# Five-tap tokenizer convolution split by token parity, entry fill moved, first q/k parts on GpSimd

## The diff under test

The tokens of x are loaded and transposed with even and odd ones apart. For each batch three products over the even tokens (taps 0, 2, 4), two over the odd (taps 1, 3) and three over sums of neighbours (with summed weights) replace ten products; the even outputs are the first plus the second, the odd outputs the third less the second and less the first shifted by one. GpSimd makes the sums of tokens, ScalarE copies the even part, VectorE adds and subtracts the parts and adds the bias, ScalarE clips each parity. The next batch's transposes stand ahead of the third group of products.

At the entry to the periods 20 constant products are put ahead of the first scores, and the 5 at step 0 of batch 0 are taken out. For batches 1 to 7 the first parts of q and k are cast by GpSimd from `qf`, in place of ScalarE.

```diff
-FILL_ROWS = 12
+FILL_ROWS, FILL_ENTRY = 12, 20
...
-        xT = sb("xT", [P, 2, T])
+        xT = sb("xT", [P, 2, 2, T // 2 + 1])
+        x_sum = sb("x_sum", [P, 2, T // 2])
+        W_sum = sb("W_sum", [P, 2, P])
+        even_part = sb("even_part", [P, 2, H2 + 1])
+        both_parts = sb("both_parts", [P, 2, H2])
+        h_raw = sb("h_raw", [P, 2, 2, H2])
...
+            def load_x(u, batch):
+
+                for q in range(2):
+                    sp.dma_start(x_sb[0:XR, u, 3 * q:3 * q + 3, :],
+                                 batch.rearrange("(t p q) f -> q p t f", p=XR, q=2)[q]).then_inc(s_xin[u], 16)
+
             for u in range(2):
-                sp.dma_start(x_sb[0:XR, u], x[u].rearrange("(t p) f -> p t f", p=XR)).then_inc(s_xin[u], 16)
+                load_x(u, x[u])
...
-                for part, ready, before in ((0, s_p1, 4 * fb - 2), (1, s_p2, 2 * fb - 2), (2, s_p3, 2 * fb - 2)):
+                for part, ready, before in ((0, s_p1, 2 * fb - 2), (1, s_p2, 2 * fb - 2), (2, s_p3, 2 * fb - 2)):
...
+            def x_sums(b):
+
+                u = b % 2
+                pool.wait_ge(s_xT, b + 1)
+                if b == 0:
+                    pool.wait_ge(s_pad, 1)
+                if b >= 2:
+                    pool.wait_ge(s_conv, 3 * (b - 1))
+                nc.gpsimd.tensor_tensor(x_sum[:, u, :], xT[:, u, 1, 0:T // 2], xT[:, u, 0, 1:T // 2 + 1], ALU.add
+                                        ).then_inc(s_x_sum, 1)
+
+            x_sums(0)
+            x_sums(1)
...
+            for b in range(2, B):
+                x_sums(b)
...
+                        parts_free(pool, w, 0, fb)
+                        nc.gpsimd.tensor_copy(parts[:, w, 0, 0:N], qf[:, w, :]).then_inc(s_p1, 1)
+                        pool.wait_ge(s_p1, 2 * (fb - 1) + w + 1)
...
-            def columns(p, u, first):
-                pe.wait_ge(s_xin[u], 16 * (p + 1))
-                if not first:
-                    pe.wait_ge(s_xT, 2 * p + u - 1)
+            def conv_bank(b, part):
+                n = 2 + 3 * (b % 2) + part
+                return pair[n // 2][:, n % 2, :]
+
+            def columns(b):
+                u = b % 2
+                pe.wait_ge(s_xin[u], 32 * (b // 2 + 1))
+                if b:
+                    pe.wait_ge(s_xT, b)
                 for t in range(NT):
-                    last = nc.tensor.transpose(pair[u][:, t // 3, XR * (t % 3):XR * (t % 3 + 1)],
+                    last = nc.tensor.transpose(pair[0][:, t // 3, XR * (t % 3):XR * (t % 3 + 1)],
                                                x_sb[0:XR, u, t, :], ident[0:XR, 0:XR])
                 last.then_inc(s_xps, 1)
 
-            def convolution(p, u, first):
-                pe.wait_ge(s_xT, 2 * p + u + 1)
-                if not first:
-                    pe.wait_ge(s_h, 2 * p + u - 1)
-                for f in range(2):
-                    for c in range(TAPS):
-                        last = mm(pair[2 + u][:, f, 0:H2], W_cols[:, c, :], xT[:, u, H2 * f + c:H2 * f + c + H2],
-                                  c == 0, c == TAPS - 1)
+            def even_taps(b):
+
+                pe.wait_ge(s_xT, b + 1)
+                if b == 0:
+                    pe.wait_ge(s_pad, 1)
+                if b >= 2:
+                    pe.wait_ge(s_even, b - 1)
+                for c in range(3):
+                    last = mm(conv_bank(b, 0)[:, 0:H2 + 1], W_cols[:, 2 * c, :], xT[:, b % 2, 0, c:c + H2 + 1], c == 0, c == 2)
                 last.then_inc(s_conv, 1)
 
-            for u in range(2):
-                columns(0, u, True)
-                convolution(0, u, True)
-            with pe.Fori(1, B // 2) as p:
-                for u in range(2):
-                    columns(p, u, False)
-                for u in range(2):
-                    convolution(p, u, False)
-            pe.wait_ge(s_xT, B)
-            pe.wait_ge(s_h, B)
+            def odd_taps(b):
+
+                if b >= 2:
+                    pe.wait_ge(s_raw, 3 * (b - 2) + 2)
+                for c in range(2):
+                    last = mm(conv_bank(b, 1)[:, 0:H2], W_cols[:, 2 * c + 1, :], xT[:, b % 2, 1, c:c + H2], c == 0, c == 1)
+                last.then_inc(s_conv, 1)
+
+            def summed_taps(b):
+
+                pe.wait_ge(s_x_sum, b + 1)
+                if b == 0:
+                    pe.wait_ge(s_wsum, 1)
+                if b >= 2:
+                    pe.wait_ge(s_raw, 3 * (b - 1))
+                for c in range(3):
+                    weight = W_sum[:, c, :] if c < 2 else W_cols[:, 4, :]
+                    last = mm(conv_bank(b, 2)[:, 0:H2], weight, x_sum[:, b % 2, c:c + H2], c == 0, c == 2)
+                last.then_inc(s_conv, 1)
+
+            columns(0)
+            for b in range(B):
+                even_taps(b)
+                odd_taps(b)
+                if b < B - 1:
+                    columns(b + 1)
+                summed_taps(b)
+            pe.wait_ge(s_raw, 3 * (B - 1))
...
-                if b < 0:
+                if b < 0 or (b, j) == (0, 0):
...
+                    pe.wait_ge(s_f_qf, 2)
+                    constants(FILL_ENTRY, pair[2][:, 0, :])
...
-            def tok(p, first):
-                for u in range(2):
-                    act.wait_ge(s_xps, 2 * p + u + 1)
-                    if not first:
-                        act.wait_ge(s_conv, 2 * p + u - 1)
-                    nc.scalar.activation(halves(xT[:, u, :]), pair[u][:, :, 0:T // 2], ACT.Copy).then_inc(s_xT, 1)
-                if first:
-                    act.wait_ge(s_w_bias, 16)
-                for u in range(2):
-                    act.wait_ge(s_conv, 2 * p + u + 1)
-                    nc.scalar.activation(halves(hT[:, 2 * p + u, 0:N]), pair[2 + u][:, :, 0:H2], ACT.Relu,
-                                         bias=vec[:, 0:1]).then_inc(s_h, 1)
-
-            tok(0, True)
-            with act.Fori(1, B // 2) as p:
-                tok(p, False)
+            def x_columns(b):
+                act.wait_ge(s_xps, b + 1)
+                if b >= 2:
+                    act.wait_ge(s_conv, 3 * (b - 1))
+                nc.scalar.activation(xT[:, b % 2, :, 0:T // 2], pair[0][:, :, 0:T // 2], ACT.Copy).then_inc(s_xT, 1)
+
+            def even_copy(b):
+                n = 2 + 3 * (b % 2)
+                act.wait_ge(s_conv, 3 * b + 1)
+                if b >= 2:
+                    act.wait_ge(s_raw, 3 * (b - 2) + 2)
+                nc.scalar.activation(even_part[:, b % 2, :], pair[n // 2][:, n % 2, 0:H2 + 1], ACT.Copy).then_inc(s_even, 1)
+
+            def activated(b, parity):
+                act.wait_ge(s_raw, 3 * b + (1, 3)[parity])
+                nc.scalar.activation(hT[:, b, 0:N].rearrange("p (m q) -> p q m", q=2)[:, parity, :],
+                                     h_raw[:, b % 2, parity, :], ACT.Relu).then_inc(s_h, 1)
+
+            x_columns(0)
+            for b in range(B):
+                even_copy(b)
+                if b:
+                    activated(b - 1, 1)
+                if b < B - 1:
+                    x_columns(b + 1)
+                activated(b, 0)
+            activated(B - 1, 1)
...
-                    parts_free(act, 0, 0, fb)
-                    nc.scalar.activation(parts[:, 0, 0, tokens], product, ACT.Identity, bias=q2b_s[:], scale=SCALE
-                                         ).then_inc(s_p1, 1)
...
-                    parts_free(act, 1, 0, fb)
-                    nc.scalar.activation(parts[:, 1, 0, tokens], product, ACT.Identity, bias=qkvb[:, 1, :]
...
-            with dve.Fori(0, B // 2) as p:
-                for u in range(2):
-                    dve.wait_ge(s_h, 2 * p + u + 1)
-                    for f in range(2):
-                        nc.vector.bn_stats(stats[:, 2 * p + u, f, :], hT[:, 2 * p + u, H2 * f:H2 * (f + 1)]
-                                           ).then_inc(s_bst, 1)
+            dve.wait_ge(s_wc, 2)
+            nc.vector.tensor_tensor(W_sum[:], W_cols[:, 0:4:2, :], W_cols[:, 1:4:2, :], ALU.add).then_inc(s_wsum, 1)
+
+            def batch_stats(b):
+                for q in range(2):
+                    dve.wait_ge(s_h, 2 * b + q + 1)
+                    nc.vector.bn_stats(stats[:, b, q, :], hT[:, b, 0:N].rearrange("p (m q) -> p q m", q=2)[:, q, :]
+                                       ).then_inc(s_bst, 1)
+
+            def conv_outputs(b):
+
+                u = b % 2
+                n = 2 + 3 * u
+                odd = pair[(n + 1) // 2][:, (n + 1) % 2, 0:H2]
+                summed = pair[(n + 2) // 2][:, (n + 2) % 2, 0:H2]
+                dve.wait_ge(s_even, b + 1)
+                dve.wait_ge(s_conv, 3 * b + 2)
+                if b >= 2:
+                    dve.wait_ge(s_h, 2 * (b - 1))
+                nc.vector.scalar_tensor_tensor(h_raw[:, u, 0, :], odd, vec[:, 0:1], even_part[:, u, 0:H2], ALU.add, ALU.add
+                                               ).then_inc(s_raw, 1)
```

(21 more changed lines are left out.)

## The computation

```python
# x: (8, 750, 128), all float32
xc = concatenate([x[:, i:i + 746, :] for i in range(5)], axis=-1)
h = relu(einsum('btf,of->bto', xc, W) + b)          # tokenizer: five taps over time
h = gamma * (h - mean) * rsqrt(var + 1e-5) + beta   # mean, var over batch and time
h = h + attention(layernorm(h))                     # one head, 746 keys
h = h + topk_attention(layernorm(h))                # 8 heads of width 16, the 16 best of 746 keys per query
```

## The kernel as it stood

| | |
|---|---|
| median of 3 runs | 1252.52 us (1250.86 to 1253.61) |
| profiled execution | 1251.73 us, span 1250.0 us |
| TensorE (PE) busy | 1150.2 us (92%) |
| VectorE (DVE) busy | 1120.7 us (90%) |
| ScalarE (ACT) busy | 982.7 us (79%) |
| GpSimd (POOL) busy | 314.9 us (25%) |

### Profiler output for the unedited kernel

One profiled execution on the slowest core, in us unless ns is written; L12 is line 12 of the kernel. 1 busy time (PEld: TensorE's weight loads), 2 busy tenths in 40 slices (PEclk: granted clock), 3 DMA queues, 4 the chain that ended last, 5 costly groups with the idle time before them and its releaser, 6 DMA issues. The chain is left out here.

```text
span 1250.0 us, 35882 instructions
## 1 busy us (share of the span) xinstructions
PE 1150.2 (92%) x13483; PEld 864.1 (69%) x13483; DVE 1120.7 (90%) x1932; ACT 982.7 (79%) x2039; POOL 314.9 (25%) x716
## 2 busy tenths in 40 slices
PE   7977899989999999999999999999999999988897
PEld 4656577767677767777677767777677767666666
DVE  1135899999999999999999999999999999999995
ACT  2234688888888888988888888888888888866775
POOL 1013112441225121441226122431235122311001
PEclk9999899999999999999999999999999999989999
DMA  3100100110001100110001100100011000100000
GB/s 87 40 0 10 56 14 21 40 40 18 14 21 59 33 18 15 58 33 21 20 14 56 33 21 20 56 27 21 21 33 44 26 21 21 59 28 16 21 21 26
DMA packets 36935, 37.58 MB, mean 30 GB/s; under 512 B 5214, under 2 KB 36638, under 8 KB 36766
## 3 DMA queue, kind: packets, MB, share of 16 engines
q1 hardware_dynamic: 36766, 35.31, 9.0%
HBM read 22.51 MB, written 12.49 MB: 28 GB/s over the span
## 5 line engine op out<-in xcount | busy, mean ns | idle before, releaser
L703 PE MATMUL pair<-stack 98*128 98x128 bf16 (+1 forms) x3072 | 463.6, 247 | 43.4 <-ACT pen L1219 33.0
L703 PEld LDWEIGHTS pair<-stack 98*128 98x128 bf16 (+1 forms) x3072 | 272.1, 98 | 234.3 <-ACT pen L1219 99.8
L1219 ACT ACTIVATE pen<-pair,top_b 128x746 bf16<-128x746 f32 x384 | 339.7, 885 | 117.2 <-DVE top_b L1377 112.6
L1364 DVE MAX8 top_a<-pair 128x8 f32<-128x746 f32 x384 | 356.8, 929 | 9.0 <-PE pair L703 8.6
L1210 ACT ACTIVATE wT<-pair 128x384 f32<-128x384 f32 x768 | 335.7, 496 | 36.3 <-PE pair L703 35.6
L1377 DVE MAX8 top_b<-rest 128x8 f32<-128x746 f32 x384 | 355.6, 926 | 8.1 <-issue 0.4
L1370 DVE MATCH_REPLACE8 rest<-top_a,pair 128x746 f32<-128x746 f32 x384 | 354.8, 924 | 0.9 <-issue 0.9
L703 PE MATMUL pair<-neg_big,pen 128*128 128x128 bf16 x2304 | 309.4, 220 | 0.0
L703 PEld LDWEIGHTS pair<-neg_big,pen 128*128 128x128 bf16 x2304 | 225.7, 98 | 2.8
L674 POOL CAST shift<-top_a 128x2 bf16<-128x2 f32 x192 | 37.0, 193 | 642.0 <-DVE top_a L1364 504.4
L703 PE MATMUL pair<-W_cols,wo_cols 128*128 128x128 f32 x1042 | 166.5, 290 | 8.7 <-ACT qf L1185 3.7
(11 more groups left out here) (158 smaller groups left out, 1192.4 us busy)
## 6 DMA issues: line engine op xcount, KB each, us to landing
qk_parts<-parts SPq DMA_DIRECT2D x48, 192.0 KB, 2.1
stack<-qk_parts SPq DMA_DIRECT2D x126, 72.0 KB
stack<-qk_parts SPq DMA_DIRECT2D x126, 48.0 KB
stack<-qk_parts SPq DMA_DIRECT2D x126, 24.0 KB
x_sb<-in_x_dram SPq DMA_DIRECT2D x8, 375.0 KB
out_dram<-res SPq DMA_DIRECT2D x7, 320.0 KB
out_dram<-res SPq DMA_DIRECT2D x8, 53.0 KB
W_rows<-in_L_tok_W_dram SPq DMA_DIRECT2D x1, 320.0 KB, 2.8
```

The source lines that it names most:

```text
L703: return nc.tensor.matmul(o, lhsT=l, rhs=r, start=start, stop=stop, skip_group_check=True)
L1219: nc.scalar.activation(halves(pen[:, s, 0:N]), pair[s][:, :, 0:H2], ACT.Relu, bias=top_b[:, s, 7:8], scale=-1.0).then_inc(s_pen, 1)
L1364: apart(nc.vector.max(top_a[:, s, :], pair[s][:, :, 0:H2])).then_inc(s_ta, 1)
```

## Expected

The prediction took TensorE's number of products to bound the tokenizer and VectorE the periods. Its sum was 1252.5 - 10.7 (tokenizer) - 4.1 (entry) = 1237.7 us, forecast as 1237.5 us, between 1232 and 1243.

## Measured

The kernel now needs 1.5% less time.

The changed kernel took 1233.39 us (median of 4 runs, 1232.95 to 1234.80) against 1253.07 us before (4 runs, 1250.86 to 1253.61). The ratio is 0.985, with a 95% interval of 0.983 to 0.987: faster by 16 to 21 us.

The account below looks back on a forecast made before the run.

Parts of the forecast that it names:

- 10.7 us for the tokenizer: Tokenizer: 32 of TensorE's 160 product instructions go away, 32 x 53.5/160 = 10.7 us, and the gain reaches the end whole.
- 4.1 us for the entry: Entry to the periods: fill keeps the clock up, returning VectorE's 4.10 us wait for the second pair of scores.
- nothing for the periods: Periods: VectorE is busy nearly throughout, so relieving ScalarE of 28 instructions buys little; the sum contains no term for it.
- the sums stay hidden: Tokenizer: added work per batch (ScalarE 2.5 us, VectorE under 3, GpSimd about 1) hides behind nearly 7 us of TensorE.
- case for 1276 us: Casts delay GpSimd's shift 2 us in two periods of seven batches; tokenizer additions stall TensorE, cancelling its saving; slower: 0.03.
- the 53.5 us that the forecast divided: Tokenizer: TensorE's time for the convolution's 160 product instructions before the change, used to size the 32 removed.
- waits only 3.1 us: Tokenizer before the change: the convolution's products wait 3.1 us for copied columns, so the number of products sets its length.
- the fill of twenty constant products keeps the clock up: Entry: twenty constant products, some 5.5 us at full clock, end before the data arrive and should keep the clock up.
- 0 to within 2 us: Periods: ScalarE's relief buys little and GpSimd's 14 casts should fit its idle time, an effect of 0 to within 2 us.
- the 1.2 us estimated: Periods: length of each of GpSimd's 14 casts, about 1.2 us, twice the 0.593 of half a row.

## Looking back

### Why the prediction was right, and where its steps missed

The forecast was 1237.5 us (1232 to 1243): 10.7 us for the tokenizer, 4.1 us for the entry and nothing for the periods (the sum itself is 1237.7 us). The median is 1233.39 us: inside the range, 4.1 us lower. With the new tokenizer alone the kernel took 1238.29 us, 14.4 us less than the kernel before; the changed kernel, with the entry and the moved parts of q and k besides, took another 4.9 us less.

**The main cause is the number of TensorE's products in the tokenizer, as forecast.** A convolution instruction costs 0.314 to 0.316 us before and after, and the changed kernel issues 128 in place of 160. With the 32 instructions put back as repeats in the changed kernel, the time rose by 9.8 us, from 1233.4 to 1243.2 us, and a batch from 5.66 to 6.92 us.

**That the sums stay hidden was right.** GpSimd's sums took 0.85 us per batch and the products on them waited 0.0 us. ScalarE was busy for 2.2 us and VectorE for 2.6 us of a batch of 5.66 us. So the longer chain of additions did not hold TensorE up, which was one half of the forecast's case for 1276 us.

**That the tokenizer's gain is the products alone was too small: it is a term mis-sized, 10.7 us forecast and 13.2 us measured up to the batch norm's output (12.5 to 12.7 us in three other kernels with this tokenizer).** At the spacing of the later batches the 32 instructions are 32 x 0.315 = 10.1 us; the 53.5 us that the forecast divided hold a slow start, 8.55 us for the first twenty. Most of the rest is the order of work. The old order had TensorE transpose two batches back to back and then wait for the copies, 0.96 us per batch, which the forecast took as unchanged. With the next batch's transposes between two groups of products the same work takes 0.64 us and no wait. With the 32 instructions put back, so ten products per batch in the new order, TensorE still reached the output of the batch norm 2.2 us earlier than the kernel before. The forecast's "waits only 3.1 us" counted idle time alone; that the transposes themselves pack better among products was left out. At VectorE's first MAX8 of the periods the lead was 12.6 us, as the DMA issues of the parts of q and k took 0.65 us longer in this execution (8.24 us in place of 7.58 us).

**That the fill of twenty constant products keeps the clock up, and that this brings 4 us, was wrong in its mechanism; the gain was 2.7 us and has another cause.** In the changed kernel the granted clock still fell: at the first scores it was 0.50, and they took 1.43 us as before. In a kernel with the same fill and the five constant products of the periods' first step put back, the clock was full at the arrival (first scores in 0.85 us), and it fell to 0.50 right behind them. Without the fill the second pair of scores came no later (VectorE's MAX8 on them 16.6 us after the end of q against 17.1 us with it). With the fill kept and the five products back, it came 19.4 us after the end of q, as in the kernel before (19.5 us). The entry's gain is the removal of these five products, which ran for 2.50 us at the low clock, behind a wait of 0.66 us, in TensorE's order ahead of the scores that VectorE waited for. The forecast named these products as standing in the way, but tied the gain to the clock. That its 4.1 us came near is luck: the change took the products out as well.

The Trainium skill, "TensorE: Matmul & The Clock Gate", section "Part 1: The HAM clock gate", has it that the throttled state is the default and that activity releases it. By that rule the clock can fall back once TensorE stands idle behind the fill, and the trace of the changed kernel agrees: 0.50 at 114 us, after a fill that ended at 110.2 us.

**"0 to within 2 us" for the periods was right, at its upper end, though the sum put them at nothing.** At seven places, one in each of seven batches, 0.28 to 0.30 us were gained, 2.0 us together, where ScalarE has one copy less to make; the kernel with the new tokenizer alone, in which ScalarE still makes these parts, lacks them. The cast took 0.81 us, not the 1.2 us estimated. The other half of the case for 1276 us, that the casts hold up GpSimd's `shift` and with it the periods, did not come either: the time that TensorE stood idle for `shift` went from 16.9 to 18.0 us in all. That the move to GpSimd makes these steps rests on their place, on their absence with the tokenizer alone, and on their presence both without the fill and with the five products back; the move was not run by itself. In the profiled execution the periods gave 1.7 us: to these 2.0 us come 0.8 us of small steps that the kernel with the tokenizer alone shows too, and 1.1 us were lost at the start of batch 1, where the granted clock fell to 0.50 for two microseconds; the three other kernels with these periods show no such step there.

**The rest of the difference is within the spread.** The median fell by 19.7 us and the profiled span by 16.9 us. The profiled execution before took 1251.73 us, 1.3 us under its median, and the one after 1234.80 us, 1.4 us over its median.

### What to carry to other kernels

Where one engine runs through a stage without waits, count its instructions times their spacing in the timeline, and look also at how the small work between is ordered: transposes put among long products cost less than a block of them with a wait behind. Here the stage ahead of a barrier gave its gain to the end whole (a lead of 12.35 us at the first MAX8 and of 12.91 us at the start of the last batch, with the new tokenizer alone). The fill before a wait gave nothing that the traces show: once the clock was down when the data came, once it was up and fell right behind the first scores. Before adding fill at a wait, look for fill that stands in order ahead of what the bounding engine waits for; taking five such products out gave 2.7 to 3.3 us.

### What was not expected of the hardware

The first ten product instructions of the tokenizer took 5.30 us in the changed kernel and 5.97 to 6.29 us in others with the same code, against 3.30 us for the same ten in every later batch, at a recorded clock of 1.00. The kernel before shows it too (8.55 us for the first twenty, 6.54 us for the next). Weight loads of these first products in the changed kernel:

```profile
11.47 0.34 PEld L737 LDWEIGHTS pair<-xT,W_cols 128*128 128x128 f32 x1 [0.29 <-issue]
12.09 0.33 PEld L737 LDWEIGHTS pair<-xT,W_cols 128*128 128x128 f32 x1 [0.29 <-issue]
```

They stand 0.62 us apart until about 13.9 us, twice the 0.314 us of later batches. In the kernel before, a pair of float32 instructions of this size took 1.45 us at a granted clock of 0.50 and 0.79 us at 1.00. So these first products look as if they ran at 0.50 while the record says 1.00; no run shows this directly. The ten took 0.7 to 1.0 us longer in the others than in the changed kernel, which covers the difference between the 13.2 us by which the batch norm's output came earlier in the changed kernel and the 12.5 to 12.7 us in the others.
